# A four-stage network on four interleaved chains: two groups of sequences in one program, with a staggered set-out and fewer tile shapes

**Trace summary.** The page is one execution under the profiler, slowest core; times in us unless marked ns, Lnnn a source line. Parts: engine busy times, 40 slices in busy tenths (PEclk is TensorE's granted clock), DMA queues, the critical chain, the costliest instruction groups (busy, mean ns, idle before and its releaser), DMA issues. The chain is left out here.

```text
span 988.1 us, 19298 instructions
## 1 busy us (share of the span) xinstructions
PE 872.8 (88%) x7160; PEld 592.9 (60%) x7160; DVE 661.2 (67%) x2455; ACT 525.5 (53%) x1160; POOL 209.3 (21%) x533
## 2 busy tenths in 40 slices
PE   1688998988999999998857899898899999999977
PEld 1356666656677875555334566666666877655644
DVE  5587778787657566546527878787976575664563
ACT  0377787877423343434526768786862333442453
POOL 6212222213211111003112222312231121110220
PEclk9999899999899999997677999999999999999979
DMA  5000000000000000000000000000000000000000
GB/s 186 1 2 1 2 1 2 2 2 1 2 2 1 2 1 1 2 1 1 1 14 1 2 1 2 1 1 2 2 1 2 2 1 1 2 1 1 1 1 12
DMA packets 3556, 6.47 MB, mean 7 GB/s; under 512 B 2777, under 2 KB 2921, under 8 KB 3201
## 3 DMA queue, kind: packets, MB, share of 16 engines
q1 hardware_dynamic: 2946, 4.67, 1.6%
q0 software_dynamic: 512, 0.53, 0.2%
HBM read 4.59 MB, written 0.52 MB: 5 GB/s over the span
## 5 line engine op out<-in xcount | busy, mean ns | idle before, releaser
L1225 DVE TENSOR_REDUCE nm<-both 128x2 f32<-128x512 f32 x256 | 169.4, 680 | 35.6 <-PE both L537 33.9
L943 ACT ACTIVATE pr<-both 128x512 f32<-128x512 f32 x256 | 143.5, 607 | 13.2 <-PE both L554 11.8
L537 PE MATMUL both<-rT 128*128 128x256 bf16 x512 | 98.6, 287 | 12.6 <-DVE nm L1225 7.4
L554 PE MATMUL both<-rT 128*128 128x256 bf16 x512 | 96.4, 280 | 10.9 <-ACT pr L943 5.9
L1497 POOL TENSOR_SCALAR var<-mv 128x2 f32<-128x2 f32 x104 | 23.0, 221 | 345.3 <-DVE mv L1129 185.9
L1498 POOL TENSOR_TENSOR rstd<-var,minus_half 128x2 f32<-128x2 f32 x120 | 84.6, 705 | 9.8
L498 PE MATMUL both<-resident,hT 128*128 128x64 f32 (+3 forms) x384 | 73.1, 314 | 9.9 <-ACT hT L906 6.0
L930 ACT COPY rT<-both 64x1024 bf16<-64x1024 bf16 x64 | 64.4, 1006 | 26.4 <-PE both L507 25.5
L507 PE MATMUL both<-eye_b,vb 128*128 128x128 bf16 x768 | 61.3, 232 | 14.7 <-POOL vb L1524 10.3
L498 PEld LDWEIGHTS both<-resident,hT 128*128 128x128 f32 x384 | 58.4, 205 | 25.0 <-ACT hT L906 9.2
L537 PEld LDWEIGHTS both<-rT 128*128 128x128 bf16 x512 | 43.4, 102 | 44.7 <-DVE nm L1225 21.0
(11 more groups left out here) (229 smaller groups left out, 1918.6 us busy)
## 6 DMA issues: line engine op xcount, KB each, us to landing
resident<-packed SPq DMA_DIRECT2D x1, 2728.0 KB
resident<-packed SPq DMA_DIRECT2D x1, 621.6 KB
pr<-packed SPq DMA_DIRECT2D x1, 512.0 KB
out<-h SPq DMA_DIRECT2D x8, 64.0 KB
tokens<-table,ids POOLq DMA_INDIRECT x16
rT<-nmT SPq DMA_DIRECT2D x16, 4.0 KB
rT<-nmT SPq DMA_DIRECT2D x8, 1.0 KB
pr<-packed SPq DMA_DIRECT2D x1, 102.0 KB
```

Source lines behind the costliest of these rows:

```text
L537: last = pe.matmul(by_turns[n % 2][:, t * S:(t + 1) * S], qTa[c][:, n // 2, t * P:(t + 1) * P], kT[c][:, n // 2, n % 2, :], start=True, st ...
L554: last = pe.matmul(by_turns[n % 2][:, t * S:(t + 1) * S], kT[c][:, n // 2, n % 2, t * P:(t + 1) * P], qTb[c][:, n // 2, :], start=True, st ...
L943: eng.activation(pr[c][:, n, :], by_turns[n % 2][:], ACT.Exp, scale=TOK_HD ** -0.5).then_inc(sig["exp"][c], 1)
L1225: dve.tensor_reduce(nm[c][:].rearrange("p (t h) -> p t h", t=TILES)[:, :, n], by_turns[n % 2][:].rearrange("p (t s) -> p t s", t=TILES), X ...
```

**Starting point.**

| what | value |
|---|---|
| time, median of 3 | 991.19 us (990.31 to 991.73) |
| the profiled execution, its time | 989.78 us |
| the profiled execution, its span | 988.1 us |
| mean granted TensorE clock | 0.949 |
| TensorE (PE) busy | 872.8 us, 88% |
| weight loads (PEld) busy | 592.9 us, 60% |
| VectorE (DVE) busy | 661.2 us, 67% |
| ScalarE (ACT) busy | 525.5 us, 53% |
| GpSimd (POOL) busy | 209.3 us, 21% |

**Task.**

```python
def reference(x, ...):                                  # x: 8 x 256 token ids
    h = emb[x] + POS_ENC
    for l in range(4):                                  # 8 heads of width 8
        q, k, v = h @ wq[l], h @ wk[l], h @ wv[l]
        w = softmax(q @ k.T / sqrt(8))
        h = layernorm(h + (w @ v) @ wo[l] + bo[l], gamma[l], beta[l])
        h = layernorm(h + relu(h @ w1[l] + b1[l]) @ w2[l] + b2[l], gamma[l], beta[l])
    y = layernorm(h)                                    # 8 causal heads of width 64
    h = h + sum(softmax(causal(y Wk[n] (y Wq[n]).T)) (y Wvi[n]) Wvo[n] for n in range(8))
    y = layernorm(h)                                    # causal, 4 heads of 16, 2 of keys, rotary
    x2 = y + gqa(rmsnorm(y) ) @ wo
    f = rmsnorm(x2)                                     # top 2 of 8 experts, hidden 170
    h = h + x2 + sum(weights[e] * (silu(f @ w1[e].T) * (f @ w3[e].T)) @ w2[e].T for e in range(8))
    y = layernorm(h)
    h = h + softmax(Q K.T / 8) V                        # one head of width 64, with biases
    y = layernorm(layernorm(h)) * gamma + beta          # top 2 of 8 experts, hidden 128
    return h + sum(weights[e] * (gelu(y @ W1[e] + b1[e]) @ W2[e] + b2[e]) for e in range(8))
```

**Modification.** The loop and the block that clears the semaphores are gone: each chain runs its program twice in one block, its counts going on from the first pass to the second. The tables of turns are new on all five engines, with fewer yields per step. The result goes to memory from another tile than h. On TensorE, the doubled turns into both halves of the columns become single turns and two ScalarE copies; the masks of the eight-head attention are added in row halves, as its scores are; the gate selections run in the row half, or the full width, of their neighbours; the expert weights are laid out so that whole tiles come first.

```diff
-        self.n = dict(FIRST)
+    def __init__(self, g):
+        self.first = {name: FIRST.get(name, 0) + g * each for name, each in EACH.items()}
+        self.n = dict(self.first)
...
 TURNS = {
     "PE": (
-        "0123000000000000000110000001100111110020000200001111110000110021100301132022222022322322112211333331"
...
+        "0000000000000000000000000000000000010100000101110110011010100001000110110110111110101010011001000001"
+        "0100221101221100121120201010202000022102110112011221111021120212012222102021210013002302002130010333"
...
     "SP": (
-        "012301230123"
+        "0120310123230123000123112233"
...
             wait("xn", TILES + 1)
-            for t in range(TILES):
-                for a in range(2):
-                    last = pe.matmul(bs[D * a:D * a + D, t * P:(t + 1) * P], xn[c][:, t, :], eye, start=True, stop=True,
-                                     tile_position=(0, D * a))
-            last.then_inc(sig["turned"][c], 1)
-            yield
-            wait("hT")
+            turn(xn[c], bs)
+            yield
+            wait("hT", 2)
+            feats = (hT[c][0:D], xT[c][D:P])
...
+            def masked_halves(turned):
+
+                for k in range(2):
+                    for dst, r in halves:
+                        blocks = dst[:].rearrange("p (a b) -> p a b", a=2)[:, :, 0:P]
+                        last = pe.matmul(blocks, eye_rows[r, k], later_rows[r, k, turned], start=False, stop=(k == 1),
+                                         tile_position=(r.start, 0), skip_group_check=True)
+                return last
...
-                for dst in by_turns:
-                    last = masked(dst, 0)
+                last = masked_halves(0)
...
-                        last = pe.matmul(banks[k % 2][D:P, a * S:(a + 1) * S], sel_b[:, e * P:e * P + D], gT[c][:],
-                                         start=True, stop=True, tile_position=(0, D))
+                        last = pe.matmul(banks[k % 2][:, a * S:(a + 1) * S], sel_b[0:D, e * P:(e + 1) * P], gT[c][0:D],
+                                         start=True, stop=True, tile_position=(0, 0))
...
-                        pe.matmul(b[:, S:2 * S], sel_b[:, e * P:(e + 1) * P], gT[c][:], start=True, stop=True
-                                  ).then_inc(sig["wide"][c], 1)
+                        pe.matmul(b[:, S:2 * S], sel_b[D * a:D * a + D, e * P:(e + 1) * P], gT[c][D * a:D * a + D],
+                                  start=True, stop=True, tile_position=(D * a, 0)).then_inc(sig["wide"][c], 1)
...
-            eng.copy(xT[c][:], bs[:, 0:S]).then_inc(sig["hT"][c], 1)
+            eng.copy(hT[c][0:D, :], bs[0:D, 0:S]).then_inc(sig["hT"][c], 1)
+            eng.copy(xT[c][D:P], bs[0:D, 0:S]).then_inc(sig["hT"][c], 1)
...
-            sp.dma_start(out_v[:, bass.ds(g * (CHAINS * TILES) + c * TILES, TILES), :], h[c][:]).then_inc(sig["stored"][c], 16)
-
-        with nc.Fori(0, BATCH // CHAINS) as g:
...
-            with nc.Block() as block:
-                @block.sync
-                def _(sp):
-                    sp.sem_clear(sig.numbers())
+            sp.dma_start(out_v[:, (g * CHAINS + c) * TILES:(g * CHAINS + c + 1) * TILES, :], s_[c][:]).then_inc(sig["stored"][c], 16)
+            yield
+
+        def passes(program, eng, c):
+            for g in range(PASSES):
+                yield from program(eng, c, g)
...
```

More of the change, by code:

```diff
@@ L45 @@
 CHAINS = 4
+PASSES = BATCH // CHAINS
 TOK_LAYERS, TOK_HEADS, TOK_HD = 4, 8, 8
@@ L66 @@
 SILU_ROUNDS = HID_TILES // 2
+GATE_COLS = D + 8
 GELU_ROUNDS = EXPERTS // 2
@@ L162 @@
 SHARED = [
+    [("h", 2 * TILES * TOK_LAYERS + TILES), ("weights", 2)],
     [("rest_q", TILES * TOK_LAYERS), ("row_side", 3)],
@@ L183 @@
 ]
-FIRST, HOLDER = {}, {}
+OWN = {"dve": 125, "exp": 42, "hT": 21, "kT": 13, "k_parts": 10, "max": 42, "mv": 26, "oT": 11, "o_turned": 7,
+       "pool": 21, "proj": 9, "qkv": 5, "rstd": 15, "scores": 84, "turned": 22, "values": 12, "stored": 16}
+FIRST, HOLDER, EACH = {}, {}, dict(OWN)
 for group in SHARED:
@@ L189, with at @@
         at += times
+    for name, times in group:
+        EACH[name] = at
 class Counts:
-    def __init__(self):
-        self.n = dict(FIRST)
+    def __init__(self, g):
+        self.first = {name: FIRST.get(name, 0) + g * each for name, each in EACH.items()}
+        self.n = dict(self.first)
+    def at(self, name, k):
+        return self.first[name] + k
     def __call__(self, name, k=1):
-        self.n[name] = self.n.get(name, 0) + k
+        self.n[name] += k
         return self.n[name]
     def now(self, name):
-        return self.n.get(name, 0)
+        return self.n[name]
 class Signals:
@@ new lines @@
+        "3212133133211323113231301130113213321331233132333321323102300230131211301201203230231031203131313110"
+        "2102312310221212032132231223202121200232311300233033102302332210330200300310003203112013201031200001"
+        "1030111300013103311321032201231103023201132011233012113120010301030013002132030310021002010000300130"
+        "1003321103211011032113122133021302112300322000020230210123021213311121123310330031030120022300012233"
+        "0012233012220332203312333120320113032112110210131313020100320110300110201132312211032233112020331202"
@@ new lines @@
+        "0330000031001230220331220331223301222330223331023123231101102311012312131002121310131212013202312112"
+        "3232113322013303132012230223310223123022331322333323213201301202130020031023002003103220123210322330"
+        "2233122313130310231223302123320023302223032233302312312310110321123123110112132312312130230123002321"
+        "0323023012312311120320301012213321022302233232232023102332120203323233311230213220020211313203133213"
+        "213232312232133323121232312313213112321232132323232232233333"
@@ new lines @@
+        "2233300221001133222311120200203003313311331133311333111112312213102202222232220331122303000023112200"
+        "1102233032303313333333101331212023122033222222223322113120210111132211332233133333333013301002313202"
+        "0023322330011001111310223101231100113233112200022200102200102323101011130021110303303311133211321120"
+        "3210031000013000000232003221303023112211300221130132211101133311233233010022110000000300013102230233"
+        "3221032333222003332233223010232303211311111111110001100200223000122330001122332220033222333133123200"
@@ new lines @@
+        "3313123112312313121122112121220022222200000333333011003000012101201133322332220011113013302232201323"
+        "1031331331123112312313132111112200220220020202020202330011033331113001010220033330301112212111322331"
+        "1333320233021312203130333310202120020012202020002233222020022003333301110111311313133112213332212131"
+        "2123311303113232322023232333221122112112303211102313131131130000111010331333333300122332131222023010"
+        "2032102302020102111100212010200200022112200303131111111333312233030112123301002113101212222323232202"
@@ new lines @@
+        "3011330030312122110022000011030032100110303020033211123333333313111111331103332101312111130002202032"
+        "2233000002230303033223202002021212002333001012012120202012222333333331131113330303333311100202200333"
+        "2221131312322010331203201130311111223320300222020030032023020230223032002033213213232313131313100111"
+        "1100002203131212221200303130103112321121021231030131130300002002302030302030223223322331223132323232"
+        "3311110010000011111002023030101021323230201323111100112123212031213113032022323032232232323223213312"
@@ new lines @@
+        "2233333311111000000010101011110022313102222320303101303100222200213333322212303103223223302230322303"
+        "2023232333300000000011111101000101111122330113221321323023110112222333232233322331122330213102131023"
+        "2310101010110101111111002223332222232323323032310020331003202102203331220300202300030033120200020022"
+        "2233222222223313300020022132131312300103133332113323332131121312113112323212121132211111333333221111"
+        "1133222121121221223323123212122223233333333222333332222223332233333232233333"
@@ new lines @@
+        "1113332222111332221122330000110223311331133311122131322222003322000003333131331221133222222222113333"
+        "1113311000333332000220202111000001111313322331111122222003300313133311002220000000333222221111002222"
+        "2333331113331330100000011002233002211331111100001122220003333220203331122330022331111000011100011002"
+        "3232233222333223311223311110101101100222233332223332233000000011122113323232233222333223311000111112"
+        "322232300303000000022222322311133333111112221111133322222333222322333333"
@@ L448, in _ @@
                     dve.tensor_copy(later_b[:, 1, a, :], w("later_t"))
-                dve.tensor_copy(sel_b[0:GATE_ROWS, :], w("sel"))
+                for at in (0, D):
+                    dve.tensor_copy(sel_b[at:at + GATE_ROWS, :], w("sel"))
                 src = w("gelu_b2")
@@ L462, in _ @@
                 dve.wait_ge(folded, 2)
+            @block.scalar
```

(149 more changed lines are left out.)

177 lines of the change are left out of this document (44 added, 133 removed).

**Effect.** The kernel now needs 1.6% more time.

The changed kernel takes 1,008.0 us (median of 4 runs, 1,006.13 to 1,010.38) beside 991.46 us for the kernel before: ratio 1.0156, 95% interval 1.0109 to 1.0203. It is slower by about 16 us. The profiled execution took 1,009.44 us, its span is 1,007.4 us, and the mean granted clock is 0.934 instead of 0.949.

The account below looks back on a forecast made before the run. The prediction took TensorE, busy 88% of the span, to bound the kernel. Barrier 39, mixing 20 and shapes 15, minus set-out 38 and tail 10, gave 26 us less: 963 us, range 925 to 992.

Parts of the forecast that it names:

- The ramp: Set-out of the chains until chain 3 starts, about 128 us: 48 us lost, some 10 already lost before; 38 us slower.
- The tail: End of the kernel: the last chains end less densely, 10 us slower.
- The barrier: Between the groups, 460 to 540 us: without it most of 39 us of TensorE idle and low clock go.
- Mixing of stages: Token stretches: staggered chains put softmax layers beside mixture work, giving back half of TensorE's 9% idle, 20 us.
- The shapes: TensorE's turns and masks: fewer tile shapes save doubled turns and changes between row halves and full masks, 15 us.
- The rival named for the slower side: Set-out: lone chain lowers TensorE's clock, ramp costs 70 us, mixing gives nothing, about 1,015 us; slower in all 0.16.

**Why the prediction was wrong.**

The main cause of the measured time is the new tables of turns, in which the chains set out far apart. The changed kernel, without a barrier and with the new shapes, took 936.8 us when it went through the old tables (with the yields that they are counted by), in which the chains set out some 10 us apart, and 1,008.0 us with the staggered ones. Each measured beside the kernel before, these are 0.9485 and 1.0156 of its time: the tables cost 66 us (71 by the medians), more than the 51 that the rest of the change saved.

Where these 66 us lie shows in the trace. VectorE's timeline has the first instruction of each chain; in the changed kernel chain 0 begins at 26.1 us, and the others at

```profile
74.88 0.35 DVE L1182 TENSOR_TENSOR h<-tokens,resident 128x64 f32<-128x64 f32 x2
...
121.22 0.35 DVE L1182 TENSOR_TENSOR h<-tokens,resident 128x64 f32<-128x64 f32 x2
159.40 0.34 DVE L1182 TENSOR_TENSOR h<-tokens,resident 128x64 f32<-128x64 f32 x2
```

and with the old tables the last one at

```profile
54.18 0.34 DVE L1241 TENSOR_TENSOR h<-tokens,resident 128x64 f32<-128x64 f32 x2
```

Stretches of the changed kernel, the first of them chain 0's lone layer (us, then busy us of TensorE, weight loads, VectorE, ScalarE, GpSimd, then the granted clock):

```profile
26.50:66.80 40.30, 23.63 (x118) 11.45 (x118) 13.26 (x40) 11.03 (x23) 4.30 (x11) 0.89 0.00 1
...
40.00:80.00 40.00, 23.29 (x120) 13.02 (x120) 11.84 (x42) 12.55 (x29) 4.66 (x11) 0.74 0.00 1
80.00:120.00 40.00, 30.33 (x233) 18.66 (x233) 22.64 (x78) 20.00 (x40) 7.82 (x19) 0.86 0.00 1
120.00:160.00 40.00, 35.47 (x317) 23.40 (x318) 27.96 (x94) 28.53 (x65) 7.70 (x19) 0.92 0.01 1
...
920.00:960.00 40.00, 33.88 (x246) 20.22 (x245) 21.40 (x74) 20.52 (x41) 5.20 (x16) 0.91 0.01 3
960.00:1007.00 47.00, 29.86 (x178) 17.95 (x177) 20.15 (x94) 23.51 (x49) 5.27 (x16) 0.78 0.02 5
```

and the same with the old tables:

```profile
40.00:80.00 40.00, 33.12 (x299) 21.59 (x297) 32.56 (x100) 28.66 (x62) 9.06 (x23) 0.96 0.00 1
80.00:120.00 40.00, 35.95 (x355) 25.92 (x354) 31.03 (x114) 31.72 (x76) 9.81 (x24) 1.00 0.01 2
120.00:160.00 40.00, 36.45 (x346) 24.77 (x345) 33.13 (x121) 30.04 (x68) 11.34 (x27) 1.00 0.00 1
...
840.00:880.00 40.00, 38.91 (x325) 24.14 (x325) 22.56 (x74) 16.07 (x38) 5.39 (x12) 1.00 0.01 1
880.00:928.00 48.00, 37.14 (x249) 24.15 (x247) 29.02 (x152) 26.50 (x67) 8.83 (x28) 0.82 0.03 6
```

From 40 to 80 us, where chain 0 is alone until 74.88, TensorE is busy 23 of 40 us and at a clock of 0.74, between its levels of 1.2 and 2.4 GHz. Busy time times clock, added up over windows of 20 us, gives a measure of work done. The first quarter of each kernel's own sum is done at 284.3 us with the staggered tables and at 247.5 with the old ones; the middle half takes 462.8 and 457.2 us; the last quarter 260.3 and 223.2. So 37 us are lost in the ramp, 37 in the tail, and 6 between. These are the profiled executions, whose spans part by 79 us where the medians part by 71. Counted in matmuls instead, the same quarters give 44, 37 and -2, so the picture doesn't hang on the measure. With SiLU and GELU replaced by Relu in both, which takes out the table loads but one, the first count gives 35 in the ramp, 29 in the tail and 1 between.

The ramp grows with the distance. Tables made by another rule (on each engine the step that can start first goes next) took 975.4 us with chains 9 us apart, and their first quarter 253 us; with 45 us they took 1,129.6, and it 310. The tail grows with the distance too, but not with it alone: the tables with 45 us have a last quarter of 312 us and those with 9 us of 254, which is 31 more than the old tables with nearly the same set-out. So the order of the turns can make a tail as well, and how much of the change's 37 us there comes from which isn't shown.

The queue of SyncE shows the tail (start, length from the first to the end of the last, instruction, number), in the changed kernel

```profile
919.16 0.38 SPq L1553 DMA_DIRECT2D out<-s  x1
...
974.63 30.98 SPq L1553 DMA_DIRECT2D out<-s  x3
```

and with the old tables, where all four results of the second group leave within 7 us:

```profile
919.38 6.88 SPq L1653 DMA_DIRECT2D out<-s  x4
```

Point by point:

- **The ramp** was put at 38 us more than before. It costs 37 against the old tables (44 counted in matmuls). A lone layer took 40.3 us for the 40 that were estimated; its 118 matmuls are 12.3 us of TensorE at the pace of the dense stretch from 150 to 200 us (416 in 43.46 us), for the 12 that were put in. This term held.
- **The tail** was put at 10 us. It costs 29 to 37. This step failed: the chains finish one after another, and the first result of the second group leaves 86 us before the last one (974.63 + 30.98 - 919.16), where with the old tables all four leave within 7.
- **The barrier** was put at 39 us, most of the idle time and lost clock from 460 to 540 us. This step failed by the most, 34 us: the kernel before with nothing but its barrier taken out took 984.3 us, 5 less by the ratio of 0.9946, and with the new shapes in place the barrier was worth 2 us (938.8 to 936.8). What stood at the barrier itself was one idle stretch of 7.66 us. Without any barrier the clock still falls to 0.57 and 0.59, as long as four chains in step reach the last mixture and the set-out together; with the staggered tables the same 80 us run at 0.91 to 1.00.
- **Mixing of stages** was put at 20 us of gain. This step failed too, there is none to be seen: the middle half took 463 us against 457, although only with the old tables do all four chains stand at the border of the groups together in it. TensorE's busy time times clock rose from 783 to 802 us on the same 7,208 matmuls. Part of that lies in the ramp, where a matmul of the lone layer kept TensorE busy for 200 ns (118 in 23.63 us) and one of the dense stretch for 104; no run shows the rest.
- **The shapes** were put at 15 us. Alone they are worth 48: the kernel before with nothing but the new shapes took 938.8 us, 0.9513 of its time. The step counted single masks and turns and left out what the matmuls beside them pay when shapes alternate. At full clock a round of four GELU up products and the two selections behind them took 0.96 us with selections over all 128 rows, and 0.54 with selections in row halves; the four products, which weren't altered, took 0.64 and 0.43 of it. The Trainium skill's "TensorEngine Tiling (Array Packing)", Key Properties, says that changing the tiling mode drains TensorE. The trace agrees in direction (0.64 us became 0.43 for the same products); no run measured one drain.

Barrier, mixing and tail missed by 34, 20 and 27 us to the slower side, and the shapes by 33 to the faster one. From 26 us less that leads to some 22 more, near the 16 that were measured. The rival named for the slower side, a ramp of 70 us at a low clock and no gain from mixing, was half right: mixing gave nothing, and ramp and tail together cost about 74. That its 1,015 us came so near was also luck: its sum kept 39 us for the barrier and 15 for the shapes, which were 5 and 48, and the two errors cancel.

Table loads looked like a cause and aren't the one. Chains in different stages ask ScalarE for different functions, so the loads rose from 16 to 53, 37 x 1.283 = 47 us of ScalarE. With SiLU and GELU replaced by Relu, the staggered kernel took 995.2 us and the one with the old tables 926.6: still 69 us apart, where they were 66 to 71 apart with the loads. The Trainium skill's "ScalarE: Activation LUTs", What ACT_TABLE_LOAD costs, gives about 1,283 ns for a load and 1,380 ns for a drain with it. The trace agrees on the load, but no row shows the drain: a load at 982.99 us began 0.02 us after the activations before it had ended, and the next activation began at 984.28, 1.31 us after them.

What stays open: how the tail divides between the distance and the order of the turns, and how much of ramp and tail a better order could fill at the same distance. Whether the merged yields alone cost anything wasn't tried.

**What to carry to other kernels.**

Staggering chains over a bounding engine pays only if the steady state gains more than a ramp and a tail lose, and both have to be priced: between the two tables by one rule, with 9 and with 45 us, 57 us were lost at the start and 57 again at the end. Before that, look whether the engine has anything to gain. TensorE was already 87 to 99% busy in the steady stretches of the kernel before, as the lowest and the highest of them show,

```profile
60.00:100.00 40.00, 34.67 (x337) 23.20 (x337) 32.00 (x116) 28.91 (x66) 9.01 (x22) 0.99 0.01 1
...
400.00:440.00 40.00, 39.72 (x263) 22.65 (x264) 19.32 (x48) 14.84 (x31) 2.64 (x6) 1.00 0.00 1
```

and mixing brought nothing. An idle stretch beside a barrier isn't the barrier's price: ask which waits and which low clock would stay without it.

**What the runs showed of the hardware.**

- New tile shapes on TensorE, chosen so that neighbouring matmuls are alike, were worth 48 us of 987 (ratio 0.9513). At full clock the same four products took 0.64 us between selections over all 128 rows, and 0.43 between selections in row halves: the change of shape cost time beside that of the matmuls.
- 37 more table loads of 1,283 ns on ScalarE, 58% busy, did not widen the distance between the staggered and the old order: 6.7 points of the ratio with them, 7.1 without.
- The granted clock fell with the barrier and without it: from 460 to 480 us to 0.59 in the kernel before, and to 0.57 in the run without a barrier, in the routing and the first mixture rounds of four chains in step, after 17.57 of 20 us busy at 0.91. In the changed kernel it was 0.74 from 40 to 80 us, where for most of the time one chain was alone and TensorE busy 23.3 of 40 us.
